# One more batch of gathers ahead of the scatter, and a one-pass emptying of the accumulator banks, in a sparse hop on one core

### What is the reference?

```python
def step(f, _):
    msg = f[src] * edge_weight[:, None]
    agg = jax.ops.segment_sum(msg, dst, num_segments=n)
    f = (1.0 - ALPHA) * agg + ALPHA * feat_0
    return (f, None)
out, _ = jax.lax.scan(step, feat, None, length=K)      # K = 10
```

### Which lines change?

The gather runs three batches ahead of the scatter instead of two, with the same three message buffers and the same two pairs of gather banks. `evacuate` now sums the three parts by one reduction from the banks into a scratch tile in SBUF (`group_sum`), after which TensorE may overwrite the banks, and then adds that tile to `start` by a second instruction, both of whose inputs lie in SBUF.

```diff
+        group_sum = src_lo[:, 0:QB4 * D // TILES, :].rearrange("p g k -> p (g k)").rearrange("p (q f) -> p q f", q=QB4)
...
+        AHEAD = 3
...
                     def evacuate(d):
...
-                        for c in range(3):
-                            if c:
-                                dve.wait_ge(evac, d * 3 + (c + 3))
-                            nc.vector.tensor_tensor(here, here if c else start, banks[:, 4:8, c * D:(c + 1) * D], ALU.add).then_inc(evac, 1)
+                        dve.wait_ge(folded, d + 1)
+                        nc.vector.tensor_reduce(group_sum, banks[:, 4:8, 0:3 * D].rearrange("p q (c f) -> p q f c", c=3), AX, ALU.add).then_inc(evac, 1)
+                        dve.wait_ge(evac, d + 2)
+                        nc.vector.tensor_tensor(here, start, group_sum, ALU.add).then_inc(folded, 1)
...
                         if b == 0:
-                            pe.wait_ge(evac, d * 3 + 3)
+                            pe.wait_ge(evac, d + 1)
...
-                    gather(0, 0)
-                    gather(0, 1)
+                    for b in range(AHEAD):
+                        gather(0, b)
                     with pe.Fori(0, NGRP - 1) as d:
                         for b in range(NBATCH):
-                            gather(d + (b + 2) // NBATCH, (b + 2) % NBATCH)
+                            gather(d + (b + AHEAD) // NBATCH, (b + AHEAD) % NBATCH)
                             scatter(d, b)
                     for b in range(NBATCH):
-                        if b + 2 < NBATCH:
-                            gather(NGRP - 1, b + 2)
+                        if b + AHEAD < NBATCH:
+                            gather(NGRP - 1, b + AHEAD)
                         scatter(NGRP - 1, b)
```

More of the change, by code:

```diff
@@ L1017, in spmm @@
             x_taken, x_resting, x_ready, x_stored = (local(f"mul_{n}") for n in ("x_taken", "x_rest", "x_ready", "x_stored"))
-            slot_seen, ov_seen, g_seen, ov_picked, g_done, s_done, m_done, r_done, lo_done, evac, ov_done = (
-                local(f"mul_{n}") for n in ("slot_seen", "overflow_seen", "gather_seen", "overflow_picked", "gathered", "scattered", "weighted", "rest", "low", "evacuated", "overflow"))
+            folded, slot_seen, ov_seen, g_seen, ov_picked, g_done, s_done, m_done, r_done, lo_done, evac, ov_done = (
+                local(f"mul_{n}") for n in ("folded", "slot_seen", "overflow_seen", "gather_seen", "overflow_picked", "gathered", "scattered", "weighted", "rest", "low", "evacuated", "overflow"))
             ring_in = [local(f"mul_ring_in{b}") for b in range(NBATCH)]
@@ L1087, in _ @@
                         nc.vector.tensor_tensor(x_rest[:, chunk(c)], x_raw[:, chunk(c)], x_split[:, chunk(c), 1], ALU.subtract).then_inc(x_resting, 1)
-                    dve.sem_inc(evac, 3)
+                    dve.sem_inc(evac, 1)
+                    dve.sem_inc(folded, 1)
                     dve.sem_inc(m_done, 2)
@@ L1155, in _ @@
                     pe.sem_inc(s_done, 3)
-                    gather(0, 0)
-                    gather(0, 1)
+                    for b in range(AHEAD):
+                        gather(0, b)
                     with pe.Fori(0, NGRP - 1) as d:
                         for b in range(NBATCH):
-                            gather(d + (b + 2) // NBATCH, (b + 2) % NBATCH)
+                            gather(d + (b + AHEAD) // NBATCH, (b + AHEAD) % NBATCH)
                             scatter(d, b)
                     for b in range(NBATCH):
-                        if b + 2 < NBATCH:
-                            gather(NGRP - 1, b + 2)
+                        if b + AHEAD < NBATCH:
+                            gather(NGRP - 1, b + AHEAD)
                         scatter(NGRP - 1, b)
-            clear([x_taken, x_resting, x_ready, x_stored, slot_seen, ov_seen, g_seen, ov_picked, g_done, s_done, m_done, r_done, lo_done, evac, ov_done, *ring_in], ov_in)
+            clear([x_taken, x_resting, x_ready, x_stored, folded, slot_seen, ov_seen, g_seen, ov_picked, g_done, s_done, m_done, r_done, lo_done, evac, ov_done, *ring_in], ov_in)
             held.close()
```

### What does the profiler show before the change?

The page is one execution under the profiler, slowest core; times in us unless marked ns, Lnnn a source line. Parts: engine busy times, 40 slices in busy tenths (PEclk is TensorE's granted clock), DMA queues, the critical chain, the costliest instruction groups (busy, mean ns, idle before and its releaser), DMA issues. The chain is left out here.

```text
span 11911.2 us, 552709 instructions
## 1 busy us (share of the span) xinstructions
PE 9400.8 (79%) x240266; PEld 7655.1 (64%) x240266; DVE 7444.7 (63%) x17096; ACT 1838.1 (15%) x2973; POOL 5377.2 (45%) x4254
## 2 busy tenths in 40 slices
PE   5886644458888888888888885999999999958675
PEld 4665543348778787787787875555555555558575
DVE  7997669997777777777777776222222222257477
ACT  2331003420000000000000000333333333300100
POOL 0002750015555555555555554555555554425153
PEclk9998985559999999999999998999999999969698
DMA  3000013348778787787787885111111111128175
GB/s 25 0 0 0 0 25 147 147 181 273 256 260 272 260 271 259 262 271 257 255 272 257 262 271 169 18 18 18 18 18 18 18 18 17 16 97 272 49 257 169
DMA packets 479756, 1689.67 MB, mean 142 GB/s; under 512 B 166486, under 2 KB 227950, under 8 KB 477550
## 3 DMA queue, kind: packets, MB, share of 16 engines
q1 hardware_dynamic: 412926, 1632.87, 41.7%
q0 software_dynamic: 59776, 46.03, 2.9%
q10 hardware_dynamic: 6640, 4.93, 0.2%
HBM read 1521.16 MB, written 157.36 MB: 141 GB/s over the span
## 5 line engine op out<-in xcount | busy, mean ns | idle before, releaser
L1060 POOL TENSOR_TENSOR arena<-arena 128x768 f32<-128x768 f32 (+2 forms) x1800 | 2730.5, 1517 | 2005.2 <-DVE arena L1112 1999.7
L1151 PE MATMUL banks<-arena 32*128 32x144 bf16 x118800 | 2411.6, 227 | 623.2 <-DVE arena L1082 380.1
L1138 PE MATMUL banks<-arena 128*128 128x48 bf16 x58800 | 2530.6, 185 | 1.7 <-issue 1.5
L1151 PEld LDWEIGHTS banks<-arena 32*128 32x128 bf16 x118800 | 2004.9, 93 | 790.5 <-DVE arena L1082 391.1
L1138 PEld LDWEIGHTS banks<-arena 128*128 128x128 fp8e4 x58800 | 2378.2, 96 | 3.4 <-issue 3.4
L1105 DVE TENSOR_TENSOR arena<-banks,wslot 128x768 f32<-128x768 f32 (+1 forms) x1800 | 1744.5, 969 | 888.4 <-PE banks L1138 888.3
L1331 POOL DMA_INDIRECT f<-node_table,idx x1568 | 1572.5, 1003 | 1490.2 <-ACT idx L1346 1040.8
L1138 PE MATMUL banks<-xc,arena 128*128 128x48 bf16 x24500 | 2088.1, 185 | 190.6 <-DMA arena<-onehots 92.6
L1138 PEld LDWEIGHTS banks<-xc,arena 128*128 128x128 fp8e4 x24500 | 1931.4, 96 | 390.2 <-issue 201.9
L1112 DVE TENSOR_TENSOR arena<-arena 128x768 f32<-128x768 f32 (+2 forms) x1800 | 2077.9, 1154 | 84.0 <-DVE arena L1105 1.2
L1413 DVE TENSOR_TENSOR arena<-arena,banks 128x258 f32 x196 | 83.2, 424 | 2305.8 <-remote 1842.8
(11 more groups left out here) (303 smaller groups left out, 11450.5 us busy)
## 6 DMA issues: line engine op xcount, KB each, us to landing
arena<-onehots SPq DMA_DIRECT2D x1200, 768.0 KB, 4.2
arena<-onehots SPq DMA_DIRECT2D x300, 864.0 KB
arena<-onehots SPq DMA_DIRECT2D x300, 800.0 KB, 4.3
onehots<-arena SPq DMA_DIRECT2D x100, 768.0 KB, 3.2
node_table<-xc SPq DMA_DIRECT2D x11, 2352.0 KB, 17.7
f<-node_table,idx POOLq DMA_INDIRECT x1568
onehots<-arena SPq DMA_DIRECT2D x25, 864.0 KB, 3.5
onehots<-arena SPq DMA_DIRECT2D x25, 800.0 KB, 3.3
```

The costliest lines, as they stand in the source:

```text
L1060: nc.gpsimd.tensor_tensor(mp[:, b % 3, 2, 0:NTILE[b], :], mp[:, b % 3, 1, 0:NTILE[b], :], mp_b[:, b % 3, 1, 0:NTILE[b], :, 1], ALU.subtrac ...
L1138: m = nc.tensor.matmul(to, hot[:, i * P:(i + 1) * P], x_part, start=c == 0, stop=c == 2)
L1151: m = nc.tensor.matmul(banks[:, 4 + q, 0:3 * D], hot[rows, i * P:(i + 1) * P], mp_b[rows, b % 3, :, i, :, 1], start=b == 0 and i == 0, sto ...
```

### What were the times without the change?

| what | before |
|---|---|
| time, median of 3 runs | 11914.05 us (11912.7 to 11917.25) |
| time of the profiled execution | 11912.93 us |
| span of the profiled execution | 11911.2 us |
| PE busy, whole span | 9400.8 us (79%) |
| DVE busy, whole span | 7444.7 us (63%) |
| POOL busy, whole span | 5377.2 us (45%) |
| 5000 to 5100 us: PE, DVE, POOL busy | 89.17, 81.06, 60.08 us |
| the same: granted TensorE clock, DMA share | 1.00, 0.86 |
| L1105 (multiply, banks to SBUF), mean | 0.97 us |
| L1060 (second remainder, GpSimd), mean | 1.52 us |
| fetch of one batch's one-hot matrices, issue to landing | 4.2 us |
| fetch of `ov_rows`, issue to landing, 5000 to 5300 us | 4.3 us |

### What did the forecast say?

The prediction took VectorE's loop with the overflow fetch as the bound: the add ending 0.8 us later, less 0.2 to 0.6 us, likeliest net 0.35 us a group, 105 us plus some 5 us, gave 12020 us, between 11840 and 12130 us.

### Did it help?

Slower: a run takes 0.86% more time than it did.

The kernel after takes 12013.47 us in the median of 8 runs (12003.1 to 12026.69), against 11913.37 us for the kernel before in 8 runs on the same chip. The ratio is 1.0086, with a 95% interval of 1.0075 to 1.0097: 0.9% slower.

The account below looks back on a forecast made before the run.

Parts of the forecast that it names:

- VectorE and the overflow fetch set the period: In the hops' 300 groups of 17.59 us, VectorE's work and the overflow fetch set the pace, with no wait for TensorE.
- The deeper gather shortens TensorE's waits and nothing else: Gathering one batch further ahead was to shorten TensorE's waits in the hops' groups and gain nothing else.
- The emptying grows from 1.03 us: Summing the banks in each group: reduction 0.75 us, then an add held up by GpSimd, ending 0.8 us later than before.
- The overflow multiply gives back 0.2 to 0.6 us: In each group, batches 3 and 4 finish sooner and this multiply may meet a free GpSimd: 0.2 to 0.6 us less.
- The path from batch 2 to the overflow multiply keeps its length: In each group, from the end of VectorE's batch 2 to the overflow multiply's start: 6.85 us, with no change counted.
- The net, 0.35 us a group: Loss per group, 0.2 to 0.6 us, likeliest 0.35: 105 us in 300 groups, some 5 us more at the hops' starts.

### Why was the prediction right?

The kernel became 0.9% slower because the add that follows the new reduction has both inputs in SBUF and starts while GpSimd works there: it takes 0.93 us in the median, and 0.36 us where GpSimd is free. With nothing changed but the place of the scratch tile, accumulator banks instead of SBUF (and TensorE's wait for the banks put off until the add is done), the add took 0.35 us and the kernel 11815.51 us, against 11892.55 us for the kernel before on the same chip. The prediction was 12020 us, the measurement 12013.47 us.

In its steps the emptying is `evacuate`, to the start of VectorE's next multiply; the overflow multiply is VectorE's multiplication of the fetched tile `ov_rows` in batch 5; the period is the time of one group of destination nodes, of which a hop has 25. The means are of the 288 periods within the hops.

- **VectorE and the overflow fetch set the period, and no link of that loop is a wait for TensorE.** Right for most groups, too strong as stated. With the overflow fetch issued one batch earlier, and nothing else changed in the kernel before, it took 11545.87 us, 2.9% less. But in the kernel before the fetch ended the overflow multiply's wait in 195 of 300 groups only; in 41 TensorE did, and in 64 there was no wait, as VectorE came late from batch 4 after waits for TensorE. With the whole change TensorE's waits only changed their place: before scatters from 623.2 to 231.6 us, before the first gather product of each tile in the hops from 190.6 to 625.8 us.
- **The deeper gather shortens TensorE's waits and nothing else.** Wrong, and at odds with the prediction's own step on the overflow multiply, below. The deeper gather alone, with the three adds kept, took 11786.29 us, 0.9% less than before: TensorE's earlier results let VectorE and GpSimd finish batches 3 and 4 sooner, and the overflow multiply then meets a GpSimd that is free or nearly done (0.60 us to the next multiply became 0.18 us).
- **The emptying grows from 1.03 us, with a reduction of 0.75 us and an add that ends with GpSimd's work, by 0.8 us.** The mechanism was right and the reduction measured 0.745 us. The emptying grew by 0.66 us in the mean (1.05 to 1.71 us). With the reduction and its add alone, the gather left two batches ahead, the kernel took 11987.7 us, 0.8% more than before.
- **The overflow multiply gives back 0.2 to 0.6 us.** It gave back 0.43 us in the mean (0.60 to 0.17 us). But it wasn't the depth's own gain in this kernel: with the reduction and its add alone that part was already 0.21 us.
- **The path from batch 2 to the overflow multiply keeps its length.** Nearly. It grew by 0.14 us, out of two effects that the prediction didn't have: VectorE's earlier subtraction of batch 3 now holds up GpSimd's index copy (0.19 us became 0.89 us in the mean of 300), and the stretch from the fetch's start to the multiply is 0.59 us shorter. That these nearly cancel was luck, not reasoning. Nor was its length that of the one group read: 7.29 us in the mean, not 6.85 us, and the period 18.06 us, not 17.59 us.
- **The net, 0.35 us a group and 105 us in 300 groups, and some 5 us at the hops' starts.** Measured between the two profiled executions: 0.37 us in each of the 276 periods behind a hop's first, 102 us; 20 us more in the twelve first ones; 8 us less in the rest; 114.2 us in all. That the net came so close was luck in part as well: the emptying was sized 0.14 us too large, and the path to the overflow rows 0.14 us too small.

The fetch's start comes closer to the multiply although it is issued later, and most of it can be told. The indirect fetch instruction itself is 0.31 us shorter in the mean (1.30 to 0.99 us): in the kernel before, those that begin within a subtraction of VectorE took 1.39 us and the others 0.99 us, and in the kernel after none begins within one. The rest is 0.28 us. In the kernel before, the fetch's landing was not what released the multiply in 100 of the 288 groups, and it came 5.09 us after the fetch's start there, against 4.69 us where it was. Where the landing released it, the stretch from the fetch instruction's end to the multiply is 3.31 us before and 3.21 us after, and no kernel here shows why these differ. Nor does one show why the way from fetch to multiply is 4.24 us with the whole change but 4.07 to 4.09 us with the depth alone, with the reduction alone and with the scratch tile in the banks.

### What carries over to other kernels?

Find the loop that closes on the engine with no gaps and count only what lies in it; here a whole batch of gathering ahead turned 888 us of VectorE's waits into others, and one line that issued a fetch earlier was worth 2.9%. When an accumulation is folded into fewer instructions, look at where the scratch tile lies: here the add with two SBUF inputs cost what was left of GpSimd's instruction and 0.2 us, while the same add with one input in the banks cost its own 0.35 us. Measure the halves of a double change alone, since two halves can each remove the same collision, and its gain counts only once.

### What did the runs show of the hardware?

- An addition of VectorE over 192 columns with two SBUF inputs that starts within a GpSimd subtraction ends just behind it: 279 of 279 ended 0.21 to 0.22 us after it, and they took up to 1.06 us, against 0.36 us on a free GpSimd. A multiplication over 48 columns did the same: one took 0.86 us and ended 0.06 us after GpSimd, against 0.20 us. With one of its inputs in the banks the addition took 0.353 to 0.356 us in 300 of 300 cases, and multiplications over 768 columns of the banks 0.94 to 0.96 us. A reduction from the banks took 0.743 to 0.759 us in 300 of 300 cases, 284 of them beside work of GpSimd.
- It works the other way as well, and on the smallest instruction: GpSimd's copy of 128x1 int32 took 0.18 us when VectorE's subtraction started later, and 0.91 us when it started within it (5221.22 to 5222.68, the copy ends at 5222.72). GpSimd's indirect fetch instruction took 1.39 us in the mean when it began within a VectorE subtraction, and 0.99 us otherwise.
- One reduction over 576 bank columns with the three parts 48 columns apart took 0.745 us, and the three adds it replaced 0.34 + 0.35 + 0.35 us. With the add behind it at its free length (0.35 us) and the wait between them (0.16 to 0.18 us) the emptying took 1.17 us, and 1.04 us with the three adds.
